# A graph layer pair: gathered edge sums replaced by products with a matrix of edge counts

## The chip, the cores and the metric

The kernel runs on one core of one Trainium2 chip. The metric is the device time of one execution in microseconds (us), the median of three runs.

## The reference, cut to what matters

Two graph layers stand in front of a mixture of eight experts. There are 3125 nodes and 53125 edges, sorted by target; every feature row is 256 wide in the first layer and 512 wide in the second.

```python
def _gin_agg(h, src, dst, eps, n_nodes):
    agg = jax.ops.segment_sum(h[src], dst, num_segments=n_nodes)
    return (1.0 + eps) * h + agg
...
h = _gin_agg(x, src, dst, eps1, n)          # x: layer norm of the input, 3125 x 256
h = jax.nn.relu(h @ W1a + b1a)              # 256 -> 512
h = jax.nn.relu(h @ W1b + b1b)              # 512 -> 512
h = _gin_agg(h, src, dst, eps2, n)          # 3125 x 512
h = jax.nn.relu(h @ W2a + b2a)              # 512 -> 512
out = h @ W2b + b2b                         # 512 -> 256
...
x = x + _L0_gnn_ref(...)
x = x + _L0_ffn_ref(_layernorm(x)[None], ...)[0]   # each node: 2 of 8 experts, 256 -> 512 -> 256
```

## The kernel before

Nodes are handled in 25 tiles of 128. The edges are cut into 441 items, each of at most 128 edges with targets in one tile. For every item GpSimd gathers the 128 source rows from DRAM (an indirect DMA), VectorE makes a 128x128 one-hot table of the targets, TensorE multiplies table and rows in f32, and VectorE adds the product to the sum of the tile. This is done once for the first layer (rows of 256) and once for the second (rows of 512); when the last item of a tile is in, TensorE runs the dense products of that tile between the items. In the second layer W2a has already been applied to the rows, so that what is gathered is `g = h @ W2a`. After both layers come the gate, the scatter of the rows to their experts, and a loop over blocks of 128 rows per expert.

Of the kernel before, what the change touches and what calls it, by code (L numbers as in the profile page):

```python
# [6 lines left out]
BF16 = mybir.dt.bfloat16  # L25
I32 = mybir.dt.int32
ALU = mybir.AluOpType
ACT = mybir.ActivationFunctionType
AX_X = mybir.AxisListType.X
ds = bass.ds  # L30
# [3 lines left out]
U = 9  # L34
R = 2 * U
GT = 5
G = 3
STEPS = 9
UB = 3


def gnn_moe_kernel(nc, x, src, dst, W1a, b1a, W1b, b1b, W2a, b2a, W2b, b2b, eps1, eps2,
# [8 lines left out]
    NP = TILES * P  # L51
    CHUNKS = -(-EDGES // P)
# [15 lines left out]
    assert ITEMS == TURNS * R + U and TILES == GROUPS * GT and ITEMS + R <= BLK * P and U % G == 0  # L68
    assert H == 512 and D == 256 and E == 8 and ETAIL > 0 and TAIL > 0 and EFULL == CHUNKS - 1
    assert TURNS + 2 <= P  # L70

    with ExitStack() as ctx:
        def sb(name, shape, dt=F32):
            return ctx.enter_context(nc.sbuf_tensor(name, shape, dt))

        def S(name):
            return ctx.enter_context(nc.semaphore(name))


        xn_d = nc.dram_tensor("xn_d", [NP, D], F32).ap()  # L80
        g_d = nc.dram_tensor("g_d", [NP, H], F32).ap()
        edges_d = nc.dram_tensor("edges_d", [CHUNKS + 1, 2 * P], I32).ap()
        tables_d = nc.dram_tensor("tables_d", [(BLK + 2) * P], I32).ap()

        rows_d = nc.dram_tensor("rows_d", [(E * RB + 1) * P, RW], F32).ap()

# [3 lines left out]
        xs = sb("xs", [P, TILES, D])  # L90

        early = sb("early", [P, TILES * D + KD * H + KH * H])
        acc1 = early[:, 0:TILES * D].rearrange("p (t d) -> p t d", t=TILES)
        w1a = early[:, TILES * D:TILES * D + KD * H].rearrange("p (k n) -> p k n", k=KD)
        w1b = early[:, TILES * D + KD * H:TILES * D + (KD + KH) * H].rearrange("p (k n) -> p k n", k=KH)
        we1 = early[:, 0:E * KD * H].rearrange("p (e k n) -> p e k n", e=E, k=KD)


        late = sb("late", [P, TILES * H])
        acc2 = late[:, :].rearrange("p (t d) -> p t d", t=TILES)  # L100
        dst_i = late[0:EP, 0:EC].bitcast(I32)
        dst_tile = late[0:EP, EC:2 * EC].bitcast(BF16)[:, 0:EC]
        below = [late[0:EP, (t + 1) * EC:(t + 2) * EC].bitcast(BF16)[:, 0:EC] for t in range(TILES)]
        scratch = late[:, (TILES + 1) * EC:]
        item_cmp = scratch[:, 0:3 * BLK * TILES].rearrange("p (k b t) -> p k b t", k=3, b=BLK)
        per_tile = scratch[:, 3 * BLK * TILES:(3 * BLK + 6) * TILES].rearrange("p (k t) -> p k t", k=6)
        chunk_lo = scratch[:, (3 * BLK + 6) * TILES:(3 * BLK + 8) * TILES].rearrange("p (k t) -> p k t", k=2)
        rows = late[:, 0:TILES * RW].rearrange("p (t r) -> p t r", t=TILES)
        block_cmp = late[:, TILES * RW:TILES * RW + 2 * BLOCKS * E].rearrange("p (k b e) -> p k b e", k=2, b=BLOCKS)
        ys = late[:, :].rearrange("p (k t d) -> p k t d", k=2, t=TILES)  # L110
        ring = sb("ring", [P, U * H])
        flat = ring[:, :]
        slots = [[ring[:, s_ * D:s_ * D + D] for s_ in range(R)],
                 [(ring, early)[s_ // U][:, (s_ % U) * H:(s_ % U) * H + H] for s_ in range(R)]]
        item_edges_i = flat[:, 0:BLK * 2 * P].bitcast(I32).rearrange("p (b c) -> p b c", b=BLK)
        item_edges_f = flat[:, BLK * 2 * P:2 * BLK * 2 * P].rearrange("p (b c) -> p b c", b=BLK)
        gT = flat[:, 0:KD * GN].rearrange("p (k n) -> p k n", k=KD)

        xb = flat[:, 0:UB * RW].rearrange("p (u r) -> p u r", u=UB)
        yb = flat[:, UB * RW:UB * (RW + D)].rearrange("p (u d) -> p u d", u=UB)  # L120
        o = UB * (RW + D)
        xbT = flat[:, o:o + KD * P].rearrange("p (k n) -> p k n", k=KD)
        o += KD * P
        w_now = [flat[:, o + u * KD * H:o + (u + 1) * KD * H] for u in range(UB - 1)]
        assert o + (UB - 1) * KD * H <= U * H

        w2a_b2 = sb("w2a_b2", [P, KH * H])
        w2a = w2a_b2[:, :].rearrange("p (k n) -> p k n", k=KH)
        b2_all = w2a_b2[:, 0:E * D].rearrange("p (e d) -> p e d", e=E)
        w2b = sb("w2b", [P, KH, D])  # L130
        we2 = sb("we2", [P, E, KH, D])
# [5 lines left out]
        b2b_all = sb("b2b_all", [P, D])  # L137
        bg_all = sb("bg_all", [P, E])
        scale1 = sb("scale1", [P, 1])
        scale2 = sb("scale2", [P, 1])  # L140

# [3 lines left out]
        node_id = sb("node_id", [P, P])  # L145
        item_id = sb("item_id", [P, BLK])
        turn_id = sb("turn_id", [P, 2])
        expert_id = sb("expert_id", [P, GT, E])
# [3 lines left out]
        pad_rows = sb("pad_rows", [2, 2 * P], I32)  # L152
        fill = sb("fill", [P, RW])

        cnt = sb("cnt", [P, TILES])
        bound = sb("bound", [P, TILES + 1])
        bound_i = sb("bound_i", [P, 2, TILES + 1], I32)
        item_sum = sb("item_sum", [P, 5, BLK])
        item_chunk_i = sb("item_chunk_i", [P, BLK], I32)
        tables_c = sb("tables_c", [P, BLK + 2], I32)  # L160
        tables = sb("tables", [1, (BLK + 2) * P], I32)
        idx = sb("idx", [P, R], I32)

        work = sb("work", [P, 2 * BLK * P + U * P])
        src_col = work[:, 0:BLK * P].bitcast(I32)
        dst_col = work[:, BLK * P:2 * BLK * P]
        onehot = work[:, 2 * BLK * P:].rearrange("p (u n) -> p u n", u=U)
        parts = [work[:, k * TILES * E:(k + 1) * TILES * E].rearrange("p (t e) -> p t e", e=E) for k in range(8)]
        gates, top, first, second, either, at, total = parts[0:7]
        top_i = work[:, 7 * TILES * E:8 * TILES * E].bitcast(mybir.dt.uint32).rearrange("p (t e) -> p t e", e=E)  # L170
        upto = work[:, 8 * TILES * E:(9 * TILES + 1) * E].rearrange("p (t e) -> p t e", e=E)
        o = (9 * TILES + 1) * E
        slot = work[:, o:o + 2 * TILES].rearrange("p (k t) -> p k t", k=2)
        slot_i = work[:, o + 2 * TILES:o + 4 * TILES].bitcast(I32).rearrange("p (k t) -> p k t", k=2)

        stats = sb("stats", [P, TILES, 6])
        mv = sb("mv", [P, TILES, 2])
        ln = sb("ln", [P, 5, TILES])

        stage = sb("stage", [P, H])  # L180
        aT = sb("aT", [P, KH, P])
        hT = sb("hT", [P, KH, P])
        hb = sb("hb", [P, 2, H])

        w_now.append(hb[:, :, :].rearrange("p j n -> p (j n)"))
        w_now = [w.rearrange("p (k n) -> p k n", k=KD) for w in w_now]
        hbT = [hT[:, :, :], aT[:, :, :], stage[:, :].rearrange("p (k n) -> p k n", k=KH)]

# [13 lines left out]
        bank = [ctx.enter_context(nc.psum_tensor(f"bank{i}", [P, 512], F32)) for i in range(8)]  # L202


        sum_bank = [[bank[b] for b in (0, 1, 2)], [bank[b] for b in (0, 1, 2, 3, 5, 7)]]
        assert all(R % len(banks) == 0 for banks in sum_bank) and STEPS == U

        NWEIGHTS = 13
        x_in, edges_in, pad_made, pad_put, dst_in, fill_put = (
            S("x_in"), S("edges_in"), S("pad_made"), S("pad_put"), S("dst_in"), S("fill_put"))  # L210
        consts, weights_in, prep, cnt_sum = S("consts"), S("weights_in"), S("prep"), S("cnt_sum")
        chunk_ids, items_in, items_T, tables_out, tables_in = (
            S("chunk_ids"), S("items_in"), S("items_T"), S("tables_out"), S("tables_in"))
        cols_made, tables_made = S("cols_made"), S("tables_made")
        stats_made, var_made, root_made, xn_made, xn_put = (
            S("stats_made"), S("var_made"), S("root_made"), S("xn_made"), S("xn_put"))
        scaled = S("scaled")
        gathered = [[S(f"gathered{L}_{u}") for u in range(R)] for L in range(2)]
        idx_ready = [S(f"idx_ready{L}") for L in range(2)]
        item_ready = [S(f"item_ready{L}") for L in range(2)]  # L220
        item_summed = [S(f"item_summed{L}") for L in range(2)]
        item_added = [S(f"item_added{L}") for L in range(2)]
        staged = [S(f"staged{L}") for L in range(2)]
        turned = [S(f"turned{L}") for L in range(2)]

        turned_out, up, mid, mid_out, residual_ready = (
            S("turned_out"), S("up"), S("mid"), S("mid_out"), S("residual_ready"))
        up_out = [S(f"up_out{L}") for L in range(2)]
# [906 lines left out]
```

## Time and profile before

| | |
|---|---|
| median of 3 runs | 1542.08 us (1541.2 to 1542.54) |
| span of the profiled execution | 1540.3 us |
| PE busy | 1215.5 us (79%) |
| DVE busy | 906.5 us (59%) |
| POOL busy | 949.4 us (62%) |
| ACT busy | 262.2 us (17%) |
| moved by DMA | 232.18 MB, mean 151 GB/s |

PE is TensorE, DVE is VectorE, POOL is GpSimd, ACT is ScalarE. The span is that of one execution taken by the hardware profiler; the busy times are sums over it and overlap each other. An f32 product appears in the trace as two matmul records, so its time is twice the busy time per record.

### The profile page before, as it was taken

To read this page: it belongs to the slowest core of one execution; us is meant where nothing else is said; L and a number is where in the kernel's file an instruction comes from. 1 tells how busy PE (TensorE), PEld (TensorE's weight loads), DVE (VectorE), ACT (ScalarE), POOL (GpSimd) and SP (SyncE) were. 2 spreads that over 40 slices of the span, in tenths; PEclk is the share of its full clock that TensorE was granted. 3 is DMA by queue.
4 is the path that set the end of the run, shared out by engine and by line. 5 is a ranking of instruction groups with operands and counts; after the bars stand their busy time and mean duration, and the time that the engine had idled before them with its cause. 6 is when DMAs were issued, how large, how long until landed. Compare 5 with 4: busy or idle time off the path is not lost.

```text
span 1540.3 us, 26383 instructions
## 1 busy us (share of the span) xinstructions
PE 1215.5 (79%) x5148; PEld 779.1 (51%) x5149; DVE 906.5 (59%) x2842; ACT 262.2 (17%) x750; POOL 949.4 (62%) x1014
## 2 busy tenths in 40 slices
PE   0388888888887888788988988988899733999990
PEld 0156655656565666333433333333343533999980
DVE  7555555555555554567777777777777751444433
ACT  0011222122122222110010011011001201443430
POOL 1377777777777776377777777777776273222220
PEclk9979999999999999999999999999999556999995
DMA  7433444434344344477777777777776432222217
GB/s 200 128 112 112 133 132 117 126 119 133 111 131 133 112 131 114 116 209 209 210 209 209 209 210 209 209 209 210 209 209 196 162 133 66 68 75 68 68 59 253
DMA packets 107365, 232.18 MB, mean 151 GB/s; under 512 B 25471, under 2 KB 54930, under 8 KB 107213
## 3 DMA queue, kind: packets, MB, share of 16 engines
q0 software_dynamic: 62016, 187.53, 42.4%
q1 hardware_dynamic: 45324, 44.36, 9.2%
q8 instruction: 12, 0.20, 0.1%
q14 instruction: 13, 0.10, 0.0%
HBM read 204.06 MB, written 28.18 MB: 151 GB/s over the span
## 4 chain that ended last, share of the span: by engine, by line
PE 39%; POOL 21%; issue 17%; DMA 11%; DVE 4%; SPq 3%; DVEq 3%; ACT 0%; POOLq 0%; ACTq 0%
PE bank L585 17%; POOL ring L421 15%; PE bank L749 6%; PE bank L760 6%; PE bank L625 4%; DMA early<-g_d,idx 4%; POOL rows_d L444 3%; POOL early L421 3%; DMA ring<-xn_d,idx 3%; PE bank L610 3%; DMA ring<-g_d,idx 2%; DVEq L921 1%; DVE work L902 1%; SPq L299 1%; DVE late L930 1%
## 5 line engine op out<-in xcount | busy, mean ns | idle before, releaser
L585 PE MATMUL bank<-ring,work 128*128 128x256 f32 (+1 forms) x1332 | 489.7, 481 | 163.9 <-DVE work L902 59.4
L421 POOL DMA_INDIRECT ring<-xn_d,idx x441 | 420.1, 953 | 162.4 <-issue 126.7
L585 PEld LDWEIGHTS bank<-ring,work 128*128 128x128 f32 x1332 | 228.6, 196 | 381.9 <-issue 223.6
L930 DVE TENSOR_TENSOR late<-late,bank 128x512 f32 x441 | 303.1, 687 | 161.9 <-PE bank L585 114.8
L930 DVE TENSOR_TENSOR early<-early,bank 128x256 f32 x441 | 185.7, 421 | 264.5 <-PE bank L585 253.0
L421 POOL DMA_INDIRECT ring<-g_d,idx x225 | 213.4, 948 | 92.0 <-issue 49.4
L902 DVE TENSOR_SCALAR work<-node_id,work 128x128 f32<-128x128 f32 x882 | 267.2, 304 | 0.0
L421 POOL DMA_INDIRECT early<-g_d,idx x216 | 205.0, 949 | 65.8 <-issue 62.1
L585 PE MATMUL bank<-early,work 128*128 128x512 f32 x432 | 224.4, 612 | 11.3 <-DMA early<-g_d,idx 5.8
L451 POOL DMA_INDIRECT y_d<-ring,dest_i x54 | 54.3, 1005 | 162.8 <-DVE ring L1087 160.9
L585 PEld LDWEIGHTS bank<-early,work 128*128 128x128 f32 x432 | 71.1, 188 | 109.9 <-DVE late L930 79.3
L610 PEld LDWEIGHTS bank<-hT,early 128*128 128x128 f32 x800 | 101.3, 199 | 3.8 <-ACT hT L476 1.2
L610 PE MATMUL bank<-hT,early 128*128 128x128 f32 x800 | 101.7, 283 | 0.7 <-ACT hT L476 0.7
L625 PE MATMUL bank<-w2a_b,aT 128*128 128x512 f32 x200 | 93.8, 592 | 0.0
L513 ACT COPY xs<-bank 128x256 f32 (+1 forms) x25 | 9.3, 372 | 405.1 <-PE bank L625 405.1
L444 POOL DMA_INDIRECT rows_d<-late,work x50 | 49.4, 988 | 40.4 <-DVE work L1020 25.5
L749 PEld LDWEIGHTS bank<-ring 128*128 128x128 f32 x576 | 71.5, 196 | 4.0 <-ACT ring L533 2.2
L749 PE MATMUL bank<-ring 128*128 128x128 f32 x576 | 72.1, 279 | 1.5 <-DVE ring L1075 1.0
L625 PE MATMUL bank<-w2b,hT 128*128 128x256 f32 x200 | 59.1, 380 | 0.0
L476 ACT ACTIVATE aT<-bank,b1b_c 128x128 f32<-128x128 f32 x100 | 31.3, 364 | 161.9 <-PE bank L610 161.9
L1087 DVE TENSOR_TENSOR ring<-bank,w2a_b 128x256 f32<-128x256 f32 x54 | 23.0, 425 | 60.2 <-PE bank L760 60.2
L625 PEld LDWEIGHTS bank<-w2b,hT 128*128 128x128 f32 x200 | 37.9, 190 | 36.3 <-issue 34.4
(178 smaller groups left out, 1070.5 us busy)
## 6 DMA issues: line engine op xcount, KB each, us to landing
ring<-xn_d,idx POOLq DMA_INDIRECT x441, 2.8
ring<-rows_d SPq DMA_DIRECT2D x54, 129.0 KB, 2.1
g_d<-hb SPq DMA_DIRECT2D x25, 256.0 KB, 2.2
late<-y_d SPq DMA_DIRECT2D x8, 640.0 KB, 9.0
we<-in_L_ffn_W_dram SPq DMA_DIRECT2D x8, 512.0 KB, 5.2
early<-in_L_ffn_W_dram SPq DMA_DIRECT2D x1, 4096.0 KB, 14.3
ring<-g_d,idx POOLq DMA_INDIRECT x225, 3.7
early<-g_d,idx POOLq DMA_INDIRECT x216, 3.7
```

Of the source, the lines that this page charges most:

```text
L421: pool.indirect_dma_start(slots[L][s_], None, table[:, :], bass.IndirectOffsetOnAxis(idx[:, s_:s_ + 1], 0)).then_inc(gathered[L][s_], 16)
L444: pool.indirect_dma_start(rows_d[:, :], bass.IndirectOffsetOnAxis(slot_i[0:n, k, t:t + 1], 0), rows[0:n, t, :], None).then_inc(scattered, 16)
L451: pool.indirect_dma_start(y_d[:, :], bass.IndirectOffsetOnAxis(dest_i[:, u:u + 1], 0), yb[:, u, :], None).then_inc(block_put[u], 16)
L476: act.activation(out[:, m, :], bank[of][:, (m % 2) * P:(m % 2) * P + P], ACT.Relu, bias=bias[:, m:m + 1]).then_inc(done, 1)
L585: pe.matmul(banks[s_ % len(banks)][:, 0:W], onehot[:, s_ % U, :], slots[L][s_], start=True, stop=True).then_inc(item_summed[L], 1)
L610: mm = pe.matmul(bank[(3, 7)[half]][:, (m % 2) * P:(m % 2) * P + P], w1b[:, k, m * P:m * P + P], hT[:, k, :], start=(k == 0), stop=(k == K ...
L625: mm = pe.matmul(bank[6][:, 0:W], of[:, k, :], wd[:, k, :], start=(L == 0 and k == 0), stop=(k == KH - 1))
L749: mm = pe.matmul(bank[u][:, q * P:q * P + P], w_now[u][:, k, q * P:q * P + P], xbT[:, k, :], start=(k == 0), stop=(k == KD - 1))
L760: mm = pe.matmul(bank[5 + u][:, 0:D], hbT[u][:, k, :], we2[:, ds(e, 1), k, :].rearrange("p e n -> p (e n)"), start=(k == 0), stop=(k == KH ...
L902: ins = v.tensor_scalar(onehot[:, u, :], node_id[:, :], dst_col[:, ds(i, 1)], None, ALU.is_equal)
L930: v.tensor_tensor(tile(acc, t), tile(acc, t), sum_bank[L][(s_ + k) % len(sum_bank[L])][:, 0:W], ALU.add).then_inc(item_added[L], 1)
L1087: v.tensor_tensor(yb[:, u, :], bank[5 + u][:, 0:D], tile(b2_all, e), ALU.add).then_inc(by_out, 1)
```

## The change

The matrix of edge counts `A[source, target]` (3200 x 3200, padded) is built once. The targets are cut into 200 tiles of 16 and the edges into 616 items of at most 128 edges. For every item VectorE makes two one-hot tables in float16: 128x128 for the source within its tile, and 128x400 for the pair of source tile and target. TensorE multiplies them and accumulates in PSUM at an address from a register; ScalarE copies pairs of finished target tiles into strips of 256 targets and clears the banks, and SyncE stores the 13 strips in DRAM (40.96 MB). Then each layer is a dense product with `A`: the left operand is a row matrix in two float32r pieces (high part and rest), the moving operand is `A`, read from DRAM in groups of 5 source tiles x 512 targets into a ring of three. The products come out transposed, 512 targets wide, and the dense products of the first layer now work on 512 targets at a time. `(1 + eps)` goes onto the diagonal of `A` in two pieces. W2a is still applied before the second layer's sum, in f32. The gate and the scatter of a block of the second layer now stand between the sums of the next block. The expert loop is as before; its weights are loaded after the last sum.

```diff
-U = 9
-R = 2 * U
-GT = 5
-G = 3
-STEPS = 9
+DT = 16
+NB = 8
+IG = 7
+SG = 5
+BW = 4
...
     CHUNKS = -(-EDGES // P)
-    EFULL = EDGES // P
-    ETAIL = EDGES - EFULL * P
-    ITEMS = CHUNKS + TILES
-    TURNS = ITEMS // R
-    GROUPS = TILES // GT
-    GN = GT * P
-    KD, KH = D // P, H // P
-    BLK = 4
-    EP = next(p for p in range(P, 0, -1) if EDGES % p == 0)
-    EC = EDGES // EP
+    CFULL = EDGES // P
+    CTAIL = EDGES - CFULL * P
+    CB = -(-CHUNKS // P)
+    CLAST = CHUNKS - (CB - 1) * P
+    ATILES = NP // DT
+    ITEMS = CHUNKS + ATILES - 1
+    IGROUPS = -(-ITEMS // (2 * IG)) * 2
+    IPAD = IGROUPS * IG
+    MC = TILES * DT
...
+        a_d = nc.dram_tensor("a_d", [STRIPS, P, TILES, SW], F32).ap()
+        g_d = nc.dram_tensor("g_d", [TILES, P, 2 * H], F32).ap()
...
+            def load_group(L, b, q):
+                g = group_of(L, b, q)
+                if g >= 3:
+                    sp.wait_ge(ring_used, g - 2)
+                if q == 0:
+                    for s in strips_of(b):
+                        sp.wait_ge(strip_put[s], 16)
+                if width(b) == BW * P:
+                    sp.dma_start(ring[:, g % 3, :, :, :].bitcast(F32),
+                                 a_d[2 * b:2 * b + 2, :, q * SG:q * SG + SG, :].rearrange("u p s d -> p u s d")).then_inc(ring_in[g % 3], 16)
+                else:
+                    sp.dma_start(ring[:, g % 3, 0, :, 0:P].bitcast(F32), a_d[2 * b, :, q * SG:q * SG + SG, 0:P]).then_inc(ring_in[g % 3], 16)
+
+            for s in range(STRIPS):
+                sp.wait_ge(evac, min((s + 1) * (SW // DT), ATILES) // 2)
+                w = SW if s < STRIPS - 1 else SLAST
+                sp.dma_start(a_d[s, :, :, 0:w], strip[:, s % 2, :, 0:w].bitcast(F32)).then_inc(strip_put[s], 16)
+            for s in range(STRIPS - 2, STRIPS):
+                sp.wait_ge(strip_put[s], 16)
+            for L in range(2):
+                for b in range(BLKS):
+                    for q in range(QG):
+                        load_group(L, b, q)
...
-            def gathers(L):
-                table = (xn_d, g_d)[L]
-
-                def gather(n, s_):
-                    if s_ % G == 0:
-
-                        pool.wait_ge(idx_ready[L], n * (R // G) + (s_ // G + 1))
-                        pool.nop(nofuse=True)
-                    pool.indirect_dma_start(slots[L][s_], None, table[:, :],
-                                            bass.IndirectOffsetOnAxis(idx[:, s_:s_ + 1], 0)).then_inc(gathered[L][s_], 16)
-
-                with pool.Fori(0, TURNS) as n:
-                    for s_ in range(R):
-                        gather(n, s_)
-                for s_ in range(U):
-                    gather(TURNS, s_)
-
-            pool.wait_ge(xn_put, 16 * GROUPS)
-            gathers(0)
-            for j in range(2):
-                pool.wait_ge(g_put[j], 16 * ((TILES + 1 - j) // 2))
-            gathers(1)
+            def split_x(t):
+                pool.wait_ge(xn_hi, t + 1)
+                pool.tensor_tensor(xp[:, t, 1, :], xp_f[:, t, 1, :], xp[:, t, 0, :].bitcast(F32), ALU.subtract).then_inc(xp_made, 1)
...
+            def pair(p):
+                return psum[:, (p % 4) * 1024:(p % 4) * 1024 + 1024].rearrange("p (t c) -> p t c", t=2)[:, :, 0:MC]
+
+            def clear(p):
+                act.copy(pair(p), zero[:, :].rearrange("p (a b) -> p a b", a=1).to_broadcast([P, 2, MC])).then_inc(bank_free, 1)
+
+            def norm(t):
+                act.activation(xp_f[:, t, 1, :], xp_f[:, t, 1, :], ACT.Identity,
+                               bias=ln[:, 5, t:t + 1], scale=ln[:, 4, t:t + 1]).then_inc(xn_made, 1)
+
+            def round_x(t):
+                act.wait_ge(xn_made, t + 1)
+                act.copy(xp[:, t, 0, :], xp_f[:, t, 1, :]).then_inc(xn_hi, 1)
...
+            for p in range(ATILES // 2):
+                if p % 4 == 0:
+                    act.load(end_of, ends[0:1, p:p + 4])
+                s, c = 2 * p // (SW // DT), 2 * p % (SW // DT)
+                if c == 0 and s >= 2:
+                    act.wait_ge(strip_put[s - 2], 16)
+                act.reg_alu(end, end_of[p % 4], 1, ALU.max)
+                act.wait_ge(items_done, act.snap(end, min_val=1, max_val=IPAD))
+                act.copy(strip[:, s % 2, :, c * DT:(c + 2) * DT].rearrange("p s (t d) -> p t s d", t=2),
+                         pair(p).rearrange("p t (s d) -> p t s d", d=DT)).then_inc(evac, 1)
+                if p + NB // 2 < ATILES // 2:
+                    act.wait_ge(evac, p + 1)
+                    clear(p)
+                if p % 4 == 0 and p // 4 < TILES:
+                    norm(p // 4)
+                if p % 4 == 2 and p // 4 < TILES:
+                    round_x(p // 4)
...
-            def sum_item(L, n, s_, first):
-
-                W = (D, H)[L]
-                if s_ % G == 0:
-
-                    pe.wait_ge(item_ready[L], n * (R // G) + (s_ // G + 1))
-                banks = sum_bank[L]
-                if not (first and s_ < len(banks)):
-
-                    pe.wait_ge(item_added[L], n * R + (s_ + 1 - len(banks)))
-                pe.wait_ge(gathered[L][s_], n * 16 + 16)
-                pe.matmul(banks[s_ % len(banks)][:, 0:W], onehot[:, s_ % U, :], slots[L][s_],
-                          start=True, stop=True).then_inc(item_summed[L], 1)
...
+            reg = [pe.alloc_register(f"item{k}") for k in range(IG + 1)]
+            turn = pe.alloc_register("turn")
+            pe.wait_ge(tables_made, 2)
+            with pe.Fori(0, IGROUPS // 2) as n:
+                for h in range(2):
+                    for k in range(0, IG + 1, 4):
+                        pe.load(reg[k:k + 4], table[0:1, ds(n * 2 + h, 1), k:k + 4].rearrange("p g k -> p (g k)"))
+                    pe.reg_alu(turn, reg[IG], 1, ALU.max)
+                    pe.wait_ge(bank_free, pe.snap(turn, min_val=1, max_val=ATILES // 2))
+                    pe.wait_ge(onehots, n * 2 + (h + 1))
+                    for k in range(IG):
+                        off = pe.snap(reg[k], min_val=0, max_val=(NB - 1) * 512)
+                        pe.matmul(psum[:, ds(off, MC)], pick_s[:, h, k, :], pick_m[:, h, k, :], start=False, stop=False,
+                                  skip_group_check=True).then_inc(items_done, 1)
+
+            def sums(L, b, q):
+
+                g, w, pieces = group_of(L, b, q), width(b), (xp, gp)[L]
+                F = (KD, KH)[L]
+                base = ((b % 2) * KD, (b % 2) * 4)[L]
+                pe.wait_ge(ring_in[g % 3], 16 * (g // 3 + 1))
+                if diag_of(b, q):
+                    pe.wait_ge(diag_made, diag_upto[L, b, q])
+                for s in range(q * SG, q * SG + SG):
+                    mine = s in tiles_of(b)
+                    for k in range(2):
+                        for f in range(F):
+                            last = s == TILES - 1 and k == 1
+                            to, of = bank[base + f], pieces[:, s, k, f * P:f * P + P]
+                            moving = (ring[:, g % 3, :, s % SG, :] if w == BW * P else ring[:, g % 3, 0, s % SG, 0:P])
+                            mm = pe.matmul(to[:, 0:w], of, moving, start=(s == 0 and k == 0), stop=last and not mine)
+                            if mine:
+                                j = s - b * BW
+                                mm = pe.matmul(to[:, j * P:j * P + P], of, diag_lo[:, (L * BLKS + b) % 2, j, :], start=False, stop=last)
+                mm.then_inc(ring_used, 1)
...
+            pe.wait_ge(evac, ATILES // 2)
+            pe.wait_ge(xp_made, TILES)
             pe.wait_ge(weights_in, 16 * NWEIGHTS)
+            for q in range(QG):
+                sums(0, 0, q)
+            for b in range(BLKS):
+                L, nb = after(0, b)
+
                 if L == 1:
+                    pe.wait_ge(aT_out, (b + 1) * KD)
+                elif nb >= 2:
+                    pe.wait_ge(aT_out, (nb - 1) * KD)
+                sums(L, nb, 0)
+                up_product(b)
+                sums(L, nb, 1)
+                mid_product(b)
+                if L == 0:
+                    sums(L, nb, 2)
+                    down_product(b, (0, 1))
+                    sums(L, nb, 3)
+                    down_product(b, (2, 3))
+                    sums(L, nb, 4)
+                else:
+                    down_product(b, (0,))
+                    for q in range(2, QG):
+                        pe.wait_ge(gp_in[q], 16)
+                        if q == QG - 1:
+                            pe.wait_ge(g_lo, TILES)
+                        sums(L, nb, q)
...
+            for b in range(BLKS - 2):
+                if b >= 1:
+                    pe.wait_ge(slots_made, b)
+                sums(1, b + 1, 0)
+                out_product(b)
+                sums(1, b + 1, 1)
+                turn_rows(b)
+                sums(1, b + 1, 2)
+                gate(b)
+                sums(1, b + 1, 3)
+                place(b)
+                sums(1, b + 1, 4)
+            b = BLKS - 2
+            pe.wait_ge(slots_made, b)
+            sums(1, b + 1, 0)
+            out_product(b)
+            for q in range(1, QG):
+                sums(1, b + 1, q)
+            turn_rows(b)
+            out_product(b + 1)
+            gate(b)
+            turn_rows(b + 1)
+            place(b)
+            gate(b + 1)
+            place(b + 1)
...
+            def onehot_group(i, h):
+                for k in range(IG):
+                    v.tensor_scalar(pick_s[:, h, k, :], col_h[:, 0:P], src_low[:, ds(i + k, 1)], None, ALU.is_equal)
+                    ins = v.tensor_scalar(pick_m[:, h, k, :], col_h[:, :], key[:, ds(i + k, 1)], None, ALU.is_equal)
+                ins.then_inc(onehots, 1)
+
+            v.wait_ge(cols_read, 2)
+            for h in range(2):
+                onehot_group(h * IG, h)
+            with v.Fori(1, IGROUPS // 2) as n:
+                for h in range(2):
+                    v.wait_ge(items_done, n * (2 * IG) + (h - 1) * IG)
+                    onehot_group(n * (2 * IG) + h * IG, h)
...
+            def diag(L, b, q):
+
+                g = group_of(L, b, q)
+                if diag_of(b, q):
+                    v.wait_ge(ring_in[g % 3], 16 * (g // 3 + 1))
+                for t in diag_of(b, q):
+                    j = t - b * BW
+                    here = ring[:, g % 3, j // 2, t % SG, (j % 2) * P:(j % 2) * P + P]
+                    then(v.scalar_tensor_tensor(out=diag_f[:, :], in0=ident[:, :], scalar=scale[:, L:L + 1], in1=here.bitcast(F32),
+                                                op0=ALU.mult, op1=ALU.add))
+                    then(v.tensor_copy(here, diag_f[:, :]))
+                    ins = v.tensor_tensor(diag_lo[:, (L * BLKS + b) % 2, j, :], diag_f[:, :], here.bitcast(F32), ALU.subtract)
+                    ins.then_inc(diag_made, 1)
+                    v.wait_ge(diag_made, diag_upto[L, b, q] - len(diag_of(b, q)) + diag_of(b, q).index(t) + 1)
...
-                        v.tensor_tensor(tile(acc, t), tile(acc, t), sum_bank[L][(s_ + k) % len(sum_bank[L])][:, 0:W], ALU.add).then_inc(item_added[L], 1)
-                        if more:
-                            if k == G - 1:
-                                sources(L, i + R, s_)
-                            target(L, i + (U + k), s_ % U + k)
```

## Rows read from the trace of the kernel before

**Rows 1.** VectorE's groups by shape: count | busy us, mean ns | idle before

```profile
L902 DVE TENSOR_SCALAR work<-node_id,work 128x128 f32<-128x128 f32 x882 | 267.2, 304 | 0.0
...
L949 DVE TENSOR_SCALAR early<-early,scale 128x6400 f32<-128x6400 f32 x1 | 3.6, 3553 | 5.8 <-DMA xn_d<-early 5.8
```

**Rows 2.** TensorE's groups by shape: two records for each f32 product

```profile
L610 PE MATMUL bank<-hT,early 128*128 128x128 f32 x800 | 101.7, 283 | 0.7 <-ACT hT L476 0.7
L625 PE MATMUL bank<-w2a_b,aT 128*128 128x512 f32 x200 | 93.8, 592 | 0.0
...
L760 PE MATMUL bank<-we,aT 128*128 x144 | 34.1, 379 | 0.0
```

**Rows 3.** Stretches: length, then busy of each engine, granted clock, DMA share, GB/s

```profile
740.00:1235.00 495.00, 433.99 (x1148) 196.96 (x1146) 363.68 (x998) 52.87 (x148) 350.50 (x371) 0.96 0.70 204
1235.00:1300.00 65.00, 17.33 (x76) 15.37 (x75) 23.42 (x141) 2.61 (x7) 39.12 (x40) 0.50 0.31 104
...
1350.00:1540.00 190.00, 149.52 (x1035) 140.71 (x1033) 81.18 (x243) 60.28 (x199) 41.93 (x42) 0.91 0.34 105
```

More of the change, by code:

```diff
@@ L24 @@
 F32 = mybir.dt.float32
-BF16 = mybir.dt.bfloat16
+F32R = mybir.dt.float32r
+F16 = mybir.dt.float16
 I32 = mybir.dt.int32
+U8 = mybir.dt.uint8
 ALU = mybir.AluOpType
@@ L108, in gnn_moe_kernel @@
[L108 to L115, printed above, removed]
@@ L151, in gnn_moe_kernel @@
         block_row = sb("block_row", [P, BLOCKS])
-        pad_rows = sb("pad_rows", [2, 2 * P], I32)
         fill = sb("fill", [P, RW])
[L155 to L174, printed above, removed]
         stats = sb("stats", [P, TILES, 6])
         mv = sb("mv", [P, TILES, 2])
[L178 to L187, printed above, removed]
+        ln = sb("ln", [P, 6, TILES])
         per_expert = sb("per_expert", [P, 5, E])
@@ L220, in gnn_moe_kernel @@
[L220 to L228, printed above, removed]
-        down = [S(f"down{L}") for L in range(2)]
@@ new lines, in gnn_moe_kernel @@
+        span_c = at(o + 64, "span_c", [P, 3, CB])
+        o += 128
+        item_row = at(o, "item_row", [P, IPAD])
+        o += IPAD * 4
+        row_t = at(o, "row_t", [P, IPAD])
+        o += IPAD * 4
+        assert o <= X2
+        o = X2 + 20480
+        table = at(o, "table", [P, IGROUPS, IG + 1], I32)
+        o += IPAD // IG * (IG + 1) * 4
+        ends = at(o, "ends", [P, ATILES // 2], I32)
+        o += ATILES * 2
+        assert o <= X2 + TILES * D * 4
+        strip = at(RING, "strip", [P, 2, TILES, SW], F32R)
@@ new lines, in gnn_moe_kernel @@
+        o = Z3 + 20544
+        parts = [at(o + k * TILES * E * 4, f"part{k}", [P, TILES, E]) for k in range(7)]
+        gates, top, first, second, either, at_, total = parts
+        top_i = at(o + 7 * TILES * E * 4, "top_i", [P, TILES, E], mybir.dt.uint32)
+        o += 8 * TILES * E * 4
+        upto = at(o, "upto", [P, TILES + 1, E])
+        o += (TILES + 1) * E * 4
+        slot = at(o, "slot", [P, 2, TILES])
+        slot_i = at(o + 224, "slot_i", [P, 2, TILES], I32)
+        o += 448
+        block_cmp = at(o, "block_cmp", [P, 2, BLOCKS, E])
@@ new lines, in gnn_moe_kernel @@
+        o += 2 * BLOCKS * E * 4
+        assert o <= X2 - 4608
+        we1 = at(0, "we1", [P, E, KD, H])
+        we2 = at(32768, "we2", [P, E, KH, D])
+        b2_all = at(65536, "b2_all", [P, E, D])
+        o = 73728
+        xb = at(o, "xb", [P, UB, RW])
+        o += UB * RW * 4
+        yb = at(o, "yb", [P, UB, D])
+        o += UB * D * 4
+        xbT = at(o, "xbT", [P, KD, P])
+        o += KD * P * 4
+        w_now = [at(o + u * KD * H * 4, f"w_now{u}", [P, KD, H]) for u in range(UB)]
@@ L354, in _ @@
             middle = middle_turns(sp)
-            sp.wait_ge(scattered, 16 * 2 * TILES)
+            for k in range(2):
+                sp.wait_ge(scattered[k], 16 * 2 * sum(len(tiles_of(b)) for b in range(k, BLKS, 2)))
             sp.wait_ge(fill_put, 16 * (E + 1))
@@ new lines, in _ @@
+            for t in range(TILES):
+                split_x(t)
+            for t in range(DIRECT, FULL):
+                j = staged_slot(t) % 2
+                pool.wait_ge(g_lo, t + 1)
+                pool.dma_start(g_d[t, :, :], g_st[:, j, :, :].rearrange("p k n -> p (k n)").bitcast(F32)).then_inc(g_put[j], 16)
+            pool.wait_ge(down, TILES)
+            pool.memset(xs[:, FULL, :], 0.0).then_inc(xs_clear, 1)
+            pool.wait_ge(xs_in, 32)
+            pool.tensor_tensor(xs[:, :, :], xs[:, :, :],
+                               b2b_all[:, :].rearrange("p (t d) -> p t d", t=1).to_broadcast([P, TILES, D]),
+                               ALU.add).then_inc(xs_biased, 1)
@@ new lines, in _ @@
+            for b in range(BLKS):
+                k, n = b % 2, len(tiles_of(b))
+                if b >= 2:
+                    pool.wait_ge(scattered[k], 16 * 2 * BW * (b // 2))
+                else:
+                    pool.wait_ge(ring_used, group_of(1, 0, 0))
+                pool.iota(rows[:, k, 0:n, D:D + 1], [[P, n], [0, 1]], base=b * BW * P, channel_multiplier=1, **f32).then_inc(rows_id, 1)
+                pool.wait_ge(rows_id, b + 1)
+                pool.wait_ge(slots_made, b + 1)
+                for j, t in enumerate(tiles_of(b)):
+                    r = P if t < FULL else TAIL
+                    for c in range(2):
+                        pool.indirect_dma_start(rows_d[:, :], bass.IndirectOffsetOnAxis(slot_i[0:r, c, t:t + 1], 0),
+                                                rows[0:r, k, j, :], None).then_inc(scattered[k], 16)
@@ new lines, in _, with residual @@
+            act.wait_ge(weights_in, 16 * NWEIGHTS)
+            for b in range(BLKS):
+                take_sums(b)
+                relus(b, up, hT, b1a_c, up_out)
+                relus(b, mid, h2T, b1b_c, mid_out)
+                round_g(b)
+            def residual(b):
+                act.wait_ge(ring_used, group_of(1, b, QG))
+                if b:
+                    act.wait_ge(w2b_done, b * BW)
+                for f in range(KH):
+                    act.activation(a2T[:, f, 0:width(b)], bank[(b % 2) * 4 + f][:, 0:width(b)], ACT.Relu,
+                                   bias=b2a_c[:, f:f + 1]).then_inc(a2T_out, 1)
@@ L682, in _ @@
[L682 removed]
+            for q in range(QG):
+                sums(0, 0, q)
+            for b in range(BLKS):
+                L, nb = after(0, b)
                 if L == 1:
[L684 to L693 removed]
@@ L710, in gate_group, with gate @@
+            def gate(b):
+                n = len(tiles_of(b))
+                pe.wait_ge(xn2_out, min((b + 1) * 2, 2 * BLKS - 1))
+                for j in range(n):
                     for k in range(KD):
-                        mm = pe.matmul(bank[6][:, j * E:j * E + E], gT[:, k, j * P:j * P + P], wg[:, k, :],
+                        mm = pe.matmul(bank[(b % 2) * 4][:, j * E:j * E + E], gT[:, j, k, :], wg[:, k, :],
                                        start=(k == 0), stop=(k == KD - 1))
@@ new lines, in _ @@
+            v.wait_ge(consts, 7)
+            v.tensor_scalar(e1[:, 0:CB - 1, :], edge_d[:, 0:CB - 1, :], 4, None, ALU.arith_shift_right)
+            v.tensor_scalar(e1[0:CLAST, CB - 1, :], edge_d[0:CLAST, CB - 1, :], 4, None, ALU.arith_shift_right)
+            then(v.tensor_scalar(next_d[:, :], next_d[:, :], 4, None, ALU.arith_shift_right))
+            first_, start_, end_ = (span_c[:, k, :] for k in range(3))
+            for b in range(CB):
+                r = slice(0, CP[b])
+                v.tensor_copy(first_[r, b:b + 1], e1[r, b, 0:1])
+                v.tensor_tensor(start_[r, b:b + 1], e1[r, b, 0:1], chunk_id[r, b:b + 1], ALU.add)
@@ new lines, in _ @@
+            then(v.tensor_tensor(end_, next_d[:, :], chunk_id[:, :], ALU.add))
+            v.memset(first_[0:1, 0:1], 0.0)
+            then(v.memset(start_[0:1, 0:1], 0.0))
+            for b in range(CB):
+                r = slice(0, CP[b])
+                v.tensor_scalar(from_c[r, b, :], item_h[r, :], start_[r, b:b + 1], None, ALU.is_ge)
+                ins = v.tensor_scalar(begun[r, b, :], item_h[r, 0:ATILES], first_[r, b:b + 1], None, ALU.is_ge)
+            then(ins)
+            v.tensor_copy(key_part[0:1, 0:1], item_neg[0:1, 0:1]).then_inc(spans_made, 1)
@@ L858, in rstd_of @@
+            def rstd_of(lo, hi, roots, n_roots, made_sem):
+                veps, root, rec, quo, rstd = (ln[:, k, lo:hi] for k in range(5))
+                mean, half_gap = mv[:, lo:hi, 0], mv[:, lo:hi, 1]
+                st = [stats[:, lo:hi, k] for k in range(6)]
                 v.tensor_tensor(mean, st[1], st[4], ALU.add)
@@ new lines, in rest_of_g @@
+            def rest_of_g(b):
+                for j, t in enumerate(tiles_of(b)):
+                    n = staged_slot(t)
+                    v.wait_ge(g_hi, t + 1)
+                    hi, lo = ((gp[:, t, k, :] for k in range(2)) if n is None else (g_st[:, n % 2, k, :] for k in range(2)))
+                    v.tensor_tensor(lo, bank[4 + j], hi.bitcast(F32), ALU.subtract).then_inc(g_lo, 1)
+            for q in range(QG):
+                diag(0, 0, q)
+            diag(0, 1, 0)
+            for b in range(BLKS):
+                L, nb = after(0, b)
+                if L == 0:
+                    for q in range(1, QG):
+                        diag(L, nb, q)
+                    L2, nb2 = after(L, nb)
+                    diag(L2, nb2, 0)
+                    rest_of_g(b)
+                else:
+                    rest_of_g(b)
+                    for q in range(1, QG):
+                        diag(L, nb, q)
+                    diag(1, 1, 0)
```

866 lines of the change are left out of this document (396 added, 470 removed).

## The prediction

> Before, both layers end at about 1235 us, the gate takes 65 us more, and the experts 240 us [rows 3]. The gathers, the item products and the additions go. In their place come two stages in sequence.
>
> The build is bound by VectorE: two one-hot tables for each of 616 items. A table costs about 237 ns fixed and 0.52 ns per f32 element [rows 1]; the float16 ones should cost less per element, so I take 0.58 us per item, 357 us, between 0.47 (no cost per element) and 0.75. Edges and statistics ahead of it are an estimated 55 us. Storing the last strips and loading the first group adds about 18 us; the other stores fit beneath at the rate seen of 204 GB/s [rows 3].
>
> Then TensorE is bound by itself. An f32 product of 512 columns takes 0.94 us, one of 128 columns 0.25 us, one of 256 columns 0.47 us [rows 2]. No row shows float32r; I take one pass of four, 0.235 us. The sums are 1800 wide products, 423 us, and some 600 narrow ones at about 0.09 us, 54 us. The dense products stay f32: up and mid 141 us, W2a 94 us, W2b 47 us, turns and gate 22 us. Together 781 us. The matrix is read twice, about 200 us each, beneath that.
>
> The gate is mostly hidden now, but the last two blocks and the block tables remain, an estimated 45 us of the 65 [rows 3]. The expert loop keeps its 240 us.
>
> The sum is 55 + 357 + 18 + 781 + 45 + 240 = 1496 us; I add 20 us for waits in the build, where TensorE is lightly used and may fall to the half clock, as it did at 0.50 when it was busy for 17 of 65 us [rows 3]. The forecast is 1516 us, range 1430 to 1660.
>
> The strongest way to the slower side is that float16 tables cost as much per element as f32 ones, 0.75 us per item, 461 us for the build and 1620 us in all. Float32r at half that pace would add 423 us, about 1940 us; I hold it less likely. Faster by over 0.2% 0.55, within 0.2% 0.04, slower 0.41.

## The result and the profile after

The kernel after the change takes 1370.24 us (median of 4 runs, 1369.4 to 1371.57), against 1541.99 us (4 runs) for the kernel before on the same chip. The ratio is 0.8887, 95% interval 0.8874 to 0.89: 172 us faster. The forecast was 1516 us, with a range from 1430 to 1660 us, so the direction was right and the size was not. Beside the experiments below the kernel before took 1543.71 us (13 runs) and 1542.77 us (one run), so times of different sections can be compared to about 2 us.

The stretches of the kernel after, cut at its stages, read: length, then busy time and instructions of PE, PEld, DVE, ACT and POOL, then granted clock, DMA share, GB/s.

```profile
0.00:34.00 34.00, 10.86 (x36) 2.93 (x37) 24.84 (x91) 4.96 (x8) 4.91 (x26) 1.00 0.74 208
34.00:309.00 275.00, 177.39 (x616) 74.21 (x616) 258.84 (x1234) 183.82 (x248) 20.84 (x25) 0.71 0.33 142
309.00:323.00 14.00, 0.00 (x0) 0.00 (x0) 0.30 (x1) 0.26 (x1) 0.34 (x1) 0.50 0.83 278
323.00:348.00 25.00, 21.28 (x90) 17.91 (x91) 3.19 (x12) 0.00 (x0) 0.00 (x0) 0.81 0.58 208
348.00:690.00 342.00, 342.00 (x1164) 207.06 (x1163) 36.82 (x97) 52.41 (x82) 5.01 (x9) 1.00 0.34 118
690.00:755.00 65.00, 62.95 (x317) 51.42 (x315) 9.97 (x4) 6.03 (x15) 15.40 (x5) 1.00 0.75 273
755.00:1081.00 326.00, 325.14 (x1696) 280.18 (x1697) 75.95 (x380) 20.17 (x39) 39.50 (x46) 1.00 0.34 114
1081.00:1121.00 40.00, 8.42 (x52) 7.70 (x51) 17.17 (x108) 2.69 (x8) 11.07 (x11) 0.61 0.89 295
1121.00:1367.00 246.00, 204.52 (x1404) 192.29 (x1404) 106.87 (x336) 83.03 (x271) 53.62 (x54) 0.92 0.31 97
```

These are the preparation (34 us), the build of the matrix (275 us), the store of its last strip and the first load (14 us), the first layer (to 690 us), the second (to 1081 us), the exposed rest of the gate (40 us) and the experts (246 us). In the build VectorE is busy 258.84 of 275 us. In the layers TensorE is busy in 751 of 758 us, from 348 us to their end at a granted clock of 1.00.

The same view of the kernel before, for its first layer, second layer, and gate with expert tables (these are stretches that [rows 3] did not separate):

```profile
64.00:640.00 576.00, 473.92 (x2333) 341.24 (x2333) 301.97 (x1033) 114.67 (x300) 418.22 (x442) 0.96 0.41 120
640.00:1195.00 555.00, 492.23 (x1218) 207.13 (x1218) 404.53 (x1019) 51.23 (x144) 415.52 (x439) 0.99 0.73 208
1195.00:1295.00 100.00, 43.01 (x186) 36.69 (x186) 49.13 (x283) 12.05 (x33) 49.73 (x51) 0.53 0.37 131
```

| stage | before, us | after, us |
|---|---|---|
| preparation | 64 | 34 |
| build, last strip, first load | none | 275 + 14 |
| first layer | 576 | 367 |
| second layer | 555 | 391 |
| gate and expert tables in the open | 100 | 40 |
| experts and output | 245 | 246 |

The two layers give back 373 us, preparation 30 and the gate 60; the build takes 289. With 1 us more for the experts that makes 173 us, against 172.6 us between the two spans (1540.3 and 1367.7 us; the cuts are rounded).

Groups by shape of the kernel after, which answer to [rows 1] and [rows 2] (count | busy us, mean ns | idle before):

```profile
L949 DVE TENSOR_SCALAR pick_m<-col_h,key 128x400 f16<-128x400 f16 x616 | 193.3, 314 | 0.0
L948 DVE TENSOR_SCALAR pick_s<-col_h,src_low 128x128 f16<-128x128 f16 x616 | 163.1, 265 | 12.3 <-PE psum L665 11.9
...
L683 PE MATMUL psum<-ring,gp 128*128 128x512 f32 x1200 | 300.8, 400 | 2.5 <-DVE diag_lo L974 1.9 <-ACT aT L549 0.6
L683 PE MATMUL psum<-ring,xp 128*128 128x512 f32 x600 | 161.1, 416 | 18.4 <-DVE diag_lo L974 18.4
L712 PE MATMUL psum<-w2a,h2T 128*128 128x512 f32 x200 | 88.2, 594 | 0.5 <-ACT h2T L554 0.5
```

A float32r product is one record where an f32 product is two: 600 records are the 600 wide products of the first layer. The mean length of a record (400 ns) is not the pace. The pace stands in the chain of work that ended last, where records of one line that follow each other are merged (start us, length us, what):

```profile
390.22 6.87 PE psum L712 x16
...
408.50 9.08 PE psum L683 x40
...
766.07 6.96 PE psum L749 x32
...
1062.92 17.03 PE psum L683 x153
```

Sixteen records of W2a are 8 products, 0.859 us each. Forty records of the sums are 40 products, 0.227 us each. Thirty-two records of W2b are 16 products of 256 columns, 0.435 us each. The last line is the narrow last block: 0.111 us for a product of 128 columns, about half of 0.227 and not a quarter.

VectorE in the build shows the same thing (timeline of the kernel after: start us, length us, engine, line):

```profile
34.16 0.32 DVE L949 TENSOR_SCALAR pick_m<-col_h,key 128x400 f16<-128x400 f16 x1
34.39 0.25 DVE L948 TENSOR_SCALAR pick_s<-col_h,src_low 128x128 f16<-128x128 f16 x1
34.55 0.32 DVE L949 TENSOR_SCALAR pick_m<-col_h,key 128x400 f16<-128x400 f16 x1
34.79 0.24 DVE L948 TENSOR_SCALAR pick_s<-col_h,src_low 128x128 f16<-128x128 f16 x1
34.95 0.32 DVE L949 TENSOR_SCALAR pick_m<-col_h,key 128x400 f16<-128x400 f16 x1
```

The two tables of an item have records of 0.25 and 0.32 us, but an item begins every 0.396 us (34.16, 34.55, 34.95): each record begins before the one ahead of it has ended.

### The profile page after: what moved, and what is told of

The parts are those of the page before. It is cut to its first block, busy times and chain, and to the rows that moved or that the text cites. A ratio compares the mean times of both kernels' runs of the same rounds, so it can differ in the third digit from the quotient of the medians.

```text
span 1367.7 us, 19920 instructions
## 1 busy us (share of the span) xinstructions
PE 1152.6 (84%) x5370; PEld 833.7 (61%) x5371; DVE 533.9 (39%) x2259; ACT 353.4 (26%) x669; POOL 150.7 (11%) x175
## 4 chain that ended last, share of the span: by engine, by line
PE 71%; DVE 13%; issue 6%; DMA 5%; DVEq 2%; SPq 1%; ACT 1%; POOL 1%; POOLq 0%; ACTq 0%
PE psum L683 32%; PE psum L820 7%; PE psum L831 7%; PE psum L702 6%; PE psum L712 5%; DVE pick_m L949 5%; DVE pick_s L948 4%; PE psum L665 3%; PE psum L749 3%; PE psum L694 3%; DMA ring<-a_d 2%; PE psum L686 1%; SPq L411 1%; DVEq L948 1%; PE psum L809 1%
## 5 line engine op out<-in xcount | busy, mean ns | idle before, releaser
L683 PE MATMUL psum<-ring,gp 128*128 128x512 f32 (+1 forms) x1400 | 324.2, 382 | 2.5 <-DVE diag_lo L974 1.9
L683 PEld LDWEIGHTS psum<-ring,gp 128*128 128x128 f32 x1400 | 247.1, 188 | 49.7 <-issue 2.8
L665 PE MATMUL psum<-pick_m,pick_s 128*128 128x400 f16 x616 | 177.4, 450 | 107.3 <-DVE pick_m L949 83.1
L949 DVE TENSOR_SCALAR pick_m<-col_h,key 128x400 f16<-128x400 f16 x616 | 193.3, 314 | 0.0
L683 PE MATMUL psum<-ring,xp 128*128 128x512 f32 (+1 forms) x700 | 174.6, 398 | 18.4 <-DVE diag_lo L974 18.4
L948 DVE TENSOR_SCALAR pick_s<-col_h,src_low 128x128 f16<-128x128 f16 x616 | 163.1, 265 | 12.3 <-PE psum L665 11.9
L683 PEld LDWEIGHTS psum<-ring,xp 128*128 128x128 f32 x700 | 125.8, 190 | 52.6 <-issue 29.6
L820 PEld LDWEIGHTS psum<-xbT,w_now 128*128 128x128 f32 x864 | 106.5, 195 | 4.9 <-ACT xbT L602 2.2
L820 PE MATMUL psum<-xbT,w_now 128*128 128x128 f32 x864 | 107.2, 278 | 1.5 <-DVE w_now L1139 1.0
L831 PE MATMUL psum<-we,hbT 128*128 x432 | 102.0, 379 | 0.0
```

Source lines behind the costliest of these rows:

```text
L665: pe.matmul(psum[:, ds(off, MC)], pick_s[:, h, k, :], pick_m[:, h, k, :], start=False, stop=False, skip_group_check=True).then_inc(items_d ...
L683: mm = pe.matmul(to[:, 0:w], of, moving, start=(s == 0 and k == 0), stop=last and not mine)
L820: mm = pe.matmul(bank[u][:, q * P:q * P + P], w_now[u][:, k, q * P:q * P + P], xbT[:, k, :], start=(k == 0), stop=(k == KD - 1))
L831: mm = pe.matmul(bank[5 + u][:, 0:D], hbT[u][:, k, :], we2[:, ds(e, 1), k, :].rearrange("p e n -> p (e n)"), start=(k == 0), stop=(k == KH ...
L948: v.tensor_scalar(pick_s[:, h, k, :], col_h[:, 0:P], src_low[:, ds(i + k, 1)], None, ALU.is_equal)
L949: ins = v.tensor_scalar(pick_m[:, h, k, :], col_h[:, :], key[:, ds(i + k, 1)], None, ALU.is_equal)
```

## What held the layers before: two readings

The trace of the kernel before allows two readings. TensorE was busy in 966 of the 1131 us of both layers, so the layers may have been bound by its f32 products. But GpSimd's gathers run like a clock (timeline of GpSimd, kernel before, first layer, then second):

```profile
301.57 0.94 POOL L421 DMA_INDIRECT ring<-xn_d,idx  x1 [0.30 <-issue]
302.82 0.94 POOL L421 DMA_INDIRECT ring<-xn_d,idx  x1 [0.30 <-issue]
304.06 0.95 POOL L421 DMA_INDIRECT ring<-xn_d,idx  x1 [0.31 <-DVE idx L898]
...
902.31 0.95 POOL L421 DMA_INDIRECT early<-g_d,idx  x1 [0.30 <-issue]
903.56 0.95 POOL L421 DMA_INDIRECT early<-g_d,idx  x1 [0.30 <-issue]
904.81 0.95 POOL L421 DMA_INDIRECT early<-g_d,idx  x1 [0.30 <-issue]
```

One gather starts every 1.25 us in both layers, though the second moves rows twice as wide; 441 x 1.25 us = 551 us, which is the second layer's length and nearly the first's. Theory 1: the issue of 882 gathers held the layers. Theory 2: TensorE's f32 products did. The first two experiments separate them.

### The item products cut to a quarter, gathers kept

```diff
-                pe.matmul(banks[s_ % len(banks)][:, 0:W], onehot[:, s_ % U, :], slots[L][s_],
+                part = W if first else W // 4
+                pe.matmul(banks[s_ % len(banks)][:, 0:part], onehot[:, s_ % U, :], slots[L][s_][:, 0:part],
```

> The kernel before, but after the first 18 items of each layer the item product covers only a quarter of the columns (the rest of each sum is stale). TensorE's work per item falls from about 0.47 us (first layer) and 0.94 us (second) to a quarter, 441 x (0.35 + 0.70) = some 465 us less; the gathers and the additions stay. Theory 1, the gathers set the pace of both layers (882 issues by GpSimd at one per 1.25 us = 1102 us): the time stays within 1.5%, 1520 to 1545 us. Theory 2, TensorE's f32 products set the pace and a cheaper product is what the change brought: under 1350 us.

Measured: 1542.09 us (10 runs) against 1543.71 us (13 runs), ratio 0.9992, interval 0.9982 to 1.0001. The stretches of the two layers (columns as above):

```profile
64.00:640.00 576.00, 460.94 (x2332) 379.45 (x2332) 295.94 (x1033) 114.66 (x300) 417.05 (x441) 0.83 0.41 119
640.00:1195.00 555.00, 370.08 (x1218) 266.30 (x1218) 405.94 (x1019) 51.23 (x144) 415.80 (x440) 0.65 0.72 208
```

The same cuts as before hold the same numbers of TensorE records (2332 and 1218, against 2333 and 1218), so both layers end where they did. Some of the saved work came back as a lower clock (0.65 in the second layer, against 0.99), but TensorE still fell from 492 to 370 us busy there and nothing moved. For the second layer theory 2 falls. For the first the test is weak: with the clock at 0.83 in place of 0.96, TensorE's busy time fell only from 474 to 461 us. There the next experiment decides.

### Every second gather left out

```diff
+                    if skip and s_ % 2:
+                        return
...
-                with pool.Fori(0, TURNS) as n:
+                for s_ in range(R):
+                    gather(0, s_)
+                with pool.Fori(1, TURNS) as n:
                     for s_ in range(R):
-                        gather(n, s_)
+                        gather(n, s_, True)
                 for s_ in range(U):
-                    gather(TURNS, s_)
+                    gather(TURNS, s_, True)
...
-                pe.wait_ge(gathered[L][s_], n * 16 + 16)
+                pe.wait_ge(gathered[L][s_], 16 if s_ % 2 else n * 16 + 16)
```

> The kernel before, but after the first 18 items of each layer only every second item is gathered; the others reuse the rows that lie in their slot. Theory 1 (the gathers set the pace): the layers fall until the next engine holds them; TensorE was busy 474 of 576 us in the first and 492 of 555 us in the second, so some 1360 to 1420 us. Theory 2 (TensorE sets it): 1520 us or more.

Measured: 1418.43 us (one run), 125 us less than 1543.71 us and near the upper end of what theory 1 gave. From the first item product to the last, the first layer took 475 us in place of 554 and the second 508 in place of 554, with TensorE's work unchanged. So theory 2 falls for both layers. GpSimd now waits for others (waits of GpSimd: total us, times, longest; the kernel before first, then this one):

```profile
POOL ring L421 <- DVE idx L898: 26.2, 86, 0.3
...
POOL ring L423 <- DVE idx L902: 359.8, 206, 4.5
```

Where it does not wait, two gathers in a row still start 1.25 us apart (timeline of GpSimd with half the gathers):

```profile
304.90 0.94 POOL L423 DMA_INDIRECT ring<-xn_d,idx  x1 [2.50 <-DVE idx L902]
306.15 0.94 POOL L423 DMA_INDIRECT ring<-xn_d,idx  x1 [0.30 <-issue]
```

So the gathers set the pace, and about 125 us behind them stood another limit. Whether the 1.25 us are GpSimd's own work or something in the DMA queue behind it was not tried; it is not the bytes, since rows of 1 KB and of 2 KB have the same step.

### Both cuts at once

The two edits above together.

> The kernel before with both cuts at once: after the first 18 items of each layer every second gather is left out, and the item product covers a quarter of the columns. Theory 1 (the gathers set the pace at 1.25 us per item, and TensorE stands close behind with about 500 us per layer, as the kernel with half the gathers showed): with both away VectorE's additions and tables hold the layers, some 0.67 and 0.93 us per item, and the time is 1180 to 1330 us. Theory 2 (with half the gathers something other than TensorE held the layers): 1400 us or more.

Measured: 1395.21 us (one run). This is a miss for the number of theory 1 (1180 to 1330) and just under the bound of theory 2. TensorE is busy for 202 us less than with the gathers halved alone (957.0 in place of 1159.3), and only 23 us of it reach the end. The page's busy times, and the head of the chain that ended last:

```profile
PE 957.0 (69%) x5148; PEld 781.1 (56%) x5149; DVE 901.3 (65%) x2842; ACT 261.6 (19%) x750; POOL 548.2 (39%) x592
...
by line: issue 23.1%; PE bank L754 7.1%; PE bank L630 6.9%; PE bank L590 6.8%; PE bank L765 6.6%; DVE work L907 5.5%; DVEq L926 4.5%; PE bank L615 4.2%; DVE late L935 3.6%; PE bank L605 3.5%; POOL rows_d L448 3.4%; DVEq L934 2.6%; DVE early
```

No engine is full. The chain passes between VectorE and TensorE, with 23.1% in "issue" and more in VectorE's sequencer (DVEq). So the claim that TensorE's product time stood second is borne out for 23 us at most; behind that the item loop as a whole held the layers. Which of its hand-overs costs most was not tried.

## What the new form rests on

### The sums in f32, with one piece

```diff
-                    for k in range(2):
+                    for k in range(1):
                         for f in range(F):
-                            last = s == TILES - 1 and k == 1
-                            to, of = bank[base + f], pieces[:, s, k, f * P:f * P + P]
+                            last = s == TILES - 1 and k == 0
+                            to, of = bank[base + f], pieces[:, s, k, f * P:f * P + P].bitcast(F32)
...
+                            moving = moving.bitcast(F32)
```

(The low piece of the diagonal is multiplied in f32 too.)

> The kernel after, but the sums are made in f32 with one piece of the rows (the low piece is left out), the cheapest form without float32r. Theory 1, the dense matrix pays only because a float32r product of 512 columns takes 0.228 us against 0.86 us in f32: 900 x 0.86 in place of 1800 x 0.228 us adds about 365 us, so 1720 to 1760 us, slower than the kernel before. Theory 2, the layers are held by reading the matrix and the saving comes from dropping the gathers whatever the format: under 1450 us.

Measured: 1729.78 us (one run), 360 us slower than the kernel after and 12% slower than the kernel before (1543.71 us). The two groups of wide sums (count | busy us, mean ns | idle before):

```profile
L684 PE MATMUL psum<-ring,gp 128*128 128x512 f32 x1200 | 534.9, 593 | 0.5 <-ACT aT L549 0.5
L684 PE MATMUL psum<-ring,xp 128*128 128x512 f32 x600 | 270.3, 596 | 19.1 <-DVE diag_lo L975 19.1
```

The 1800 records are now 900 products, 805 us busy in place of 462. A dense matrix in f32 would have lost, even with half the products. Dropping the gathers is not enough.

### The low piece left out of the float32r sums

```diff
-                    for k in range(2):
+                    for k in range(1):
...
-                            last = s == TILES - 1 and k == 1
+                            last = s == TILES - 1 and k == 0
```

> The kernel after, but the sums use only the high float32r piece of the rows (the low piece is left out of the products; it is still made, stored and loaded). 900 products of 512 columns at 0.228 us and 300 narrow ones at 0.11 us go, 238 us. Theory 1, TensorE alone holds both layers: 1125 to 1150 us. Theory 2, reading the matrix through the ring of three holds a part of them: over 1180 us.

Measured: 1173.03 us (one run), 197 us less than with both pieces, where 238 had been expected: between the two ranges, 23 us above that of theory 1 and 7 us below that of theory 2. TensorE's work still accounts for most of it. TensorE's busy time fell by 222 us (1152.6 to 930.4). Some 25 us came back as waits, mostly where the second layer starts (timeline of TensorE: start us, length us, [idle before <- what ended it]):

```profile
649.62 4.82 PE L683 MATMUL psum<-ring,gp 128*128 128x512 f32 x20 [2.14 <-DMA ring<-a_d]
664.28 7.01 PE L683 MATMUL psum<-ring,gp 128*128 128x512 f32 x20 [9.83 <-DMA ring<-a_d]
675.78 5.73 PE L683 MATMUL psum<-ring,gp 128*128 128x512 f32 x17 [4.50 <-DVE diag_lo L974]
```

There the ring, the stored part of `g` and the input `x` are loaded at once. With two pieces per product TensorE's longer work covers most of it; the reads of the matrix do not hold the kernel after, but they begin to hold it where one piece is used.

### The tables of the build made once

```diff
-            def onehot_group(i, h):
-                for k in range(IG):
+            def onehot_group(i, h, ks=range(IG)):
+                for k in ks:
...
-                    onehot_group(n * (2 * IG) + h * IG, h)
+                    onehot_group(n * (2 * IG) + h * IG, h, range(IG - 1, IG))
```

> The kernel after, but in the build VectorE makes the two tables of only one item in seven after the first 14 items; the other products reuse old tables (the matrix is wrong, all products and copies stay). Theory 1, VectorE's 0.396 us per item sets the build (275 us for 616 items): the build falls to what holds next, ScalarE's 184 us or TensorE's 2.51 us per seven items, so 190 to 250 us and 1285 to 1345 us in all. Theory 2, TensorE at the half clock with its register loads and waits sets it: the build stays at about 275 us and the time at 1360 to 1375 us.

Measured: 1333.19 us (one run), 37 us less than the kernel after. The stretch of the build (columns as above):

```profile
34.00:270.00 236.00, 151.96 (x616) 68.33 (x616) 49.07 (x199) 180.40 (x247) 17.51 (x24) 0.80 0.38 163
```

The build falls from 275 to about 236 us with VectorE at 49 us busy. So VectorE did set it, as the forecast had it, but the next limit is only 39 us below. There TensorE and ScalarE, which copies out and clears the banks, take turns: in this stretch ScalarE waits 52 us for TensorE's products and TensorE 33 us for cleared banks, and of the chain that ended last 47% lies on TensorE's products and 27% on ScalarE's copies and clears. Which of the two would have to be faster was not tried.

## Why the prediction had the direction and missed the size

**The main cause of the saving.** The two layers of the kernel before were held by GpSimd's gathers, one per item of up to 128 edges and one every 1.25 us, 882 of them: 1102 of 1131 us. With TensorE's item products cut to a quarter of their columns and the gathers kept, the time did not change (ratio 0.9992, interval 0.9982 to 1.0001); with every second gather left out it fell by 125 us. The change has no gathers in the layers. In their place are 758 us in which TensorE is busy for 751, and 275 + 14 us in which the matrix is built, stored and first loaded. The layers with the build take 1047 us in place of 1131. Another 30 us come from the shorter preparation and 60 us from a gate that now runs beside the sums; these two are read from the stretches, and no run tested them alone.

**What stood behind the gathers.** With half the gathers, the layers of the old form took 1011 us from the first item product to the last product of the second layer, which is less than the 1047 us of the new layers and build. With TensorE's item products cut to a quarter of their columns as well, the whole kernel went only from 1418.43 to 1395.21 us. By these two runs the old item loop would have stopped near 1000 us even with cheaper gathers, and what the new form gains over that comes from the preparation and the gate. This is argued, not shown: a kernel with the right sums and cheaper gathers was not built.

**What makes the replacement cheap enough.** A float32r product of 512 columns runs at 0.227 us, an f32 one at 0.859 us. With the sums in f32 and only the high piece of the rows in place of both, the kernel took 1729.78 us, 12% slower than before. Leaving out the gathers is not enough: of the two forms of the dense sums that were run, only the float32r one was faster than before.

**Term by term.** The forecast added 55 us of preparation, 357 us of build plus 20 us of waits, 18 us between the stages, 781 us of TensorE, 45 us of gate and 240 us of experts. Measured were 34, 275, 14, 758, 40 and 246 us. The build accounts for 102 of the 148 us by which 1516 us lies above the profiled span of 1367.7 us, TensorE's two layers for 23 and the preparation, an estimate without a row, for 21.

**The step that failed: the price of a one-hot table.** For every item VectorE makes two one-hot tables. The forecast took the mean length of a VectorE record, 304 ns for a 128x128 f32 table, as the time from one table to the next, split it into 237 ns fixed and 0.52 ns per element, and derived 0.58 us per item, 357 us. The measured step is 0.396 us per item, 244 us; the records themselves, 0.25 and 0.32 us, add up to 0.57, nearly the forecast. So the price of a record was forecast well and its meaning was wrong: consecutive records overlap by some 0.09 us each. Even the lower bound, 0.47 us for two fixed costs and nothing per element, lies above what was measured, so no choice of the cost per element could have met it. With 244 us in place of 357 the same sum gives 1403 us. In the group of 882 tables of the kernel before, the busy time divided by the count also gives 303 ns, because in the loop each table stands between other instructions. One row of the trace of before would have told (timeline of VectorE):

```profile
50.19 1.84 DVE L902 TENSOR_SCALAR work<-node_id,work 128x128 f32<-128x128 f32 x9
```

Nine f32 tables in a row take 1.84 us, 0.204 us each, two thirds of the record's mean.

**What VectorE's step did not explain.** 244 us of tables became a build of 275 us. Items are handled in groups of seven. TensorE's seven products of a group took 2.51 us at the half clock, against 2.77 us for VectorE's tables, and VectorE was idle for 12 us in waits for TensorE. Another 12 us lie in tables that GpSimd stretched (the last section shows one). The forecast had added 20 us for TensorE at the half clock: that wait exists, but GpSimd's part of the 31 us was not thought of, so that 20 came near to 31 is in part luck. With the tables made for one item in seven, the build still took 236 us: with this item loop a cheaper table could not have brought more than 39 us.

**The pace of float32r.** No row of before showed it. The forecast assumed a quarter of the f32 price, 0.235 us; 0.227 was measured. That was a guess that held, as the forecast said itself. The rival that float32r runs at half that pace, for 1940 us, did not occur. The Trainium skill, page "FP8 and Floating Point Precision", section "TensorE Precision Notes", says that true f32 takes four passes through the array, and of "FP32 reduced precision" that the four bytes are read and truncated. If float32r is that form and takes one pass, neither of which the page says, the ratio would be 4, an estimate; the trace shows 0.859 / 0.227 = 3.8 for 512 columns.

**The other terms.** The f32 products had been taken at 0.94 us from busy time over count; back to back they run at 0.859, which is 20 us over 244 wide products; the sums' 0.235 in place of 0.227 us is another 14 us. The narrow products were taken at 0.09 us and run at 0.111, 13 us the other way. Together that is 21 of the 23 us between 781 and 758. That the matrix, read twice, would stay beneath TensorE's work was right: the sums waited 21 us in all before a product. Of this 18.4 us lie before the first group, most of it the last store and the first load, which the forecast had priced at 18 us; the diagonal of `A`, made from that load, came last. Reads became visible only when the products with the low piece were left out: 197 us were saved where 238 us of products had gone.

**What the forecast never asked.** It priced old and new by stages, and so did not need to know what had held the old layers. It took their end at 1235 us; the last product of the second layer is at 1199 us. That error cost little: the old layers do not enter the sum, and of the gate only an estimated 45 us did, where 40 were measured.

## What to carry to other kernels

Price a stream of short instructions by the distance between starts in a stretch where the same instructions stand back to back, never by the mean length of a record: here the step was a third shorter than the records together, and that made two thirds of the error. Before rating a busy engine as the bound, look for an engine whose starts are evenly spaced whatever the sizes; GpSimd was idle a quarter of the time and still set the pace of both layers. Sparse sums are worth a dense matrix only if the product is cheap enough: 1800 products at 0.227 us won by 11%, 900 at 0.86 us lost by 12%.

## What the runs showed of the hardware that was not expected

- An indirect gather of 128 rows keeps GpSimd busy for 0.94 us, and back to back one starts every 1.25 us, for rows of 1 KB and of 2 KB alike.
- GpSimd holds VectorE up in the build. While GpSimd subtracts the high piece, a table that otherwise takes 0.24 us takes 0.74 us:

```profile
299.59 0.88 POOL L450 TENSOR_TENSOR xp<-xp_f,xp 128x256 fp32r<-128x256 f32 x1 [8.72 <-ACT xp L521]
299.78 0.74 DVE L948 TENSOR_SCALAR pick_s<-col_h,src_low 128x128 f16<-128x128 f16 x1
```

  Of GpSimd's 25 subtractions 24 stretch a table so, some 12 us of the build; all 24 tables longer than 0.45 us overlap one. The Trainium skill, page "SBUF — State Buffer", section "SBUF: two separate sides", says that the port pair shared by the two engines is an exclusive lock for the whole instruction; the trace agrees: this table ends 0.05 us after GpSimd's record, with 0.5 us added.
- Less work for TensorE can cost it its clock: with the item products cut to a quarter, the granted clock of the second layer fell from 0.99 to 0.65 and that of the first from 0.96 to 0.83. The dense products of the first layer, whose shape was not touched (128x128), went from 283 to 344 ns by the mean record.
